# Second experts: input rows fetched in blocks of 32 by 32 and turned by VectorE

**Profile.** The page is one execution under the profiler, slowest core; times in us unless marked ns, Lnnn a source line. Parts: engine busy times, 40 slices in busy tenths (PEclk is TensorE's granted clock), DMA queues, the critical chain, the costliest instruction groups (busy, mean ns, idle before and its releaser), DMA issues.

```text
span 1029.0 us, 20776 instructions
## 1 busy us (share of the span) xinstructions
PE 866.9 (84%) x5592; PEld 788.1 (77%) x5592; DVE 691.9 (67%) x1816; ACT 494.6 (48%) x1115; POOL 505.1 (49%) x500
## 2 busy tenths in 40 slices
PE   5998995999993396599999999988999999999700
PEld 4887884899993395588888888877999999999700
DVE  6776884455551978999999999993444444444368
ACT  5576734677771572034444444443444444444365
POOL 2345561555553001548888878772455555545500
PEclk9998998999997556699999999997999999999955
DMA  6921025677661501011111111134776777777388
GB/s 191 408 76 35 30 76 156 204 208 210 211 209 53 134 1 42 13 40 42 55 40 54 49 46 36 39 121 130 211 208 208 213 214 210 213 206 206 106 239 251
DMA packets 172536, 138.68 MB, mean 135 GB/s; under 512 B 14382, under 2 KB 150284, under 8 KB 171212
## 3 DMA queue, kind: packets, MB, share of 16 engines
q1 hardware_dynamic: 159308, 110.94, 37.0%
q0 software_dynamic: 13184, 27.22, 7.7%
HBM read 90.80 MB, written 43.11 MB: 130 GB/s over the span
## 4 chain that ended last, share of the span: by engine, by line
PE 37%; DVE 16%; issue 7%; ACT 3%; DMA 3%; SPq 1%; DVEq 1%; POOLq 0%; POOL 0%; ACTq 0%; PEldq 0%
PE PS L661 12%; PE PS L651 12%; PE PS L701 4%; DVE ARENA L1601 4%; PE PS L722 4%; PE PS L723 2%; DVE XN L1642 2%; ACT XN_ROWS L793 2%; PE PS L642 1%; DVE B L1617 1%; DMA ARENA<-ybuf 1%; DMA ybuf<-ARENA,DST 1%; DVE WA L1663 1%; PE PS L492 1%; DVE X L1214 1%
## 5 line engine op out<-in xcount | busy, mean ns | idle before, releaser
L400 POOL DMA_INDIRECT ybuf<-ARENA,DST x220 | 210.6, 957 | 232.8 <-DVE ARENA L1526 120.7
L930 ACT ACTIVATE ARENA<-PS,ARENA 128x256 f32<-128x256 f32 x440 | 172.2, 474 | 168.2 <-PE PS L651 130.1
L661 PEld LDWEIGHTS PS<-XN,ARENA 128*128 128x128 f32 x1760 | 213.6, 192 | 5.7
L651 PE MATMUL PS<-ARENA,XN 128*128 128x256 f32 x880 | 212.1, 385 | 3.1 <-issue 1.8
L661 PE MATMUL PS<-XN,ARENA 128*128 128x128 f32 x1760 | 214.2, 275 | 0.0
L651 PEld LDWEIGHTS PS<-ARENA,XN 128*128 128x128 f32 x880 | 160.8, 193 | 23.1 <-issue 3.0
L722 PE MATMUL PS<-XN,TOEP 128*128 128x256 f32 x512 | 155.1, 385 | 6.1 <-DVE ARENA L1617 6.1
L1851 POOL TENSOR_TENSOR XN<-ARENA 128x1024 f32<-128x1024 f32 x48 | 93.7, 1977 | 114.1 <-ACT ARENA L997 114.1
L1859 POOL DMA_INDIRECT disp<-XN_ROWS,POS x128 | 126.8, 991 | 38.4 <-issue 36.5
L723 PEld LDWEIGHTS PS<-XN,TOEP 128*128 128x128 f32 x512 | 98.5, 192 | 13.6
L454 POOL DMA_INDIRECT disp<-XN_ROWS,POS x64 | 63.4, 990 | 83.8 <-DVE POS L1178 66.9
(11 more groups left out here) (234 smaller groups left out, 1396.9 us busy)
## 6 DMA issues: line engine op xcount, KB each, us to landing
XN<-in_L_ffn_w SPq DMA_DIRECT2D x142, 256.0 KB
XN<-in_L_ffn_W SPq DMA_DIRECT2D x78, 256.0 KB
ARENA<-disp SPq DMA_DIRECT2D x110, 130.0 KB, 2.3
disp<-XN SPq DMA_DIRECT2D x10, 1040.0 KB, 15.2
ARENA<-ybuf SPq DMA_DIRECT2D x32, 256.0 KB, 4.2
X<-in_L_attn_x SPq DMA_DIRECT2D x16, 256.0 KB, 3.9
ARENA<-ybuf SPq DMA_DIRECT2D x8, 512.0 KB, 7.2
ARENA<-XN_ROWS SPq DMA_DIRECT2D x16, 256.0 KB, 2.7
```

Source lines behind the costliest of these rows:

```text
L400: pool.indirect_dma_start(out=ybuf, out_offset=bass.IndirectOffsetOnAxis(ap=DST[:, q, h:h + 1], axis=0), in_=F_Y[q % 2][:, h, :], in_offse ...
L651: last = pe.matmul(PS[:, 2 + 2 * par + c // 2, (c % 2) * SLOT:(c % 2 + 1) * SLOT], F_W1[q][:, c * P:(c + 1) * P], F_X[par], start=True, st ...
L661: last = pe.matmul(PS[:, 6 + par, h * D:(h + 1) * D], F_H[par][:, c, h * P:(h + 1) * P], F_W2[q][:, c, :], start=(c == 0), stop=(c == FC - 1))
L930: last = nc.scalar.activation(F_H[par][:, c, :], PS[:, 2 + 2 * par + c // 2, (c % 2) * SLOT:(c % 2 + 1) * SLOT], func, bias=F_PAR[par][:, ...
```

**Timings so far.**

| What | Value |
|---|---|
| Time, median of 3 runs (lowest, highest) | 1032.03 us (1027.22, 1034.46) |
| Profiled execution, its own time | 1031.03 us |
| Span in the profile | 1029.0 us |
| TensorE matmul busy | 866.9 us (84%) |
| VectorE busy | 691.9 us (67%) |
| ScalarE busy | 494.6 us (48%) |
| GpSimd busy | 505.1 us (49%) |
| Packets of SyncE's DMA queue, share of 16 engines' span | 159308, 37.0% |
| Packets of GpSimd's DMA queue, share | 13184, 7.7% |

**Task.**

```python
x = L0_attn_x                                   # 32 x 256 x 128
...                                             # first layer: x = x + s * g
xn = _layernorm(x, axis=-1)
s = _L1_attn_ref(xn, ...)
g = _silu(_L1_ffn_ref(xn, ...))
x = x + s * g

def _L1_ffn_ref(x, gate_w, gate_b, w1, b1, w2, b2):
    flat = x.reshape(-1, D)                     # 8192 x 128
    logits = flat @ gate_w + gate_b
    topv, topi = lax.top_k(logits, 2)
    topw = jax.nn.softmax(topv)
    routing = jnp.zeros_like(logits).at[arange[:, None], topi].set(topw)
    def body(acc, params):                      # for each of the 8 experts
        W1e, b1e, W2e, b2e, we = params         # 128x512, 512, 512x128, 128
        h = jax.nn.gelu(flat @ W1e + b1e, approximate=False)
        return (acc + (h @ W2e + b2e) * we[:, None], None)
```

**Modification.** In the second layer the rows of a tile are fetched by four transfers, one for each group of 32 columns: the 32 columns of row 32n + j go to partition 32a + j, block n, in pieces of 128 bytes. A fifth transfer fetches the tags, 8 bytes a row. SyncE issues two of the four, ScalarE the other two and the tags, three tiles ahead of its Gelu. One VectorE instruction turns each 32 by 32 block into `F_X`; TensorE's transposes and VectorE's copy from PSUM are gone in this layer.

```diff
+        F_DW = [t4(HALVES * ROW) for _ in range(WB)]
+        F_D = [w.rearrange("p (h d) -> p h d", d=ROW) for w in F_DW]
+        F_T = [w[:, 0:SLOT].rearrange("p (n i) -> p n i", i=32) for w in F_DW]
+        F_TAG = [w[:, SLOT:].rearrange("p (h w) -> p h w", w=ROW - D) for w in F_DW]
...
+        def load_blocks(eng, t, q, parts):
+            blocks = disp[1][:, 0:D].rearrange("(n j) d -> j n d", j=32)
+            for a in parts:
+                eng.dma_start(F_T[q][32 * a:32 * (a + 1), :, :],
+                              blocks[:, bass.ds(t * (SLOT // 32), SLOT // 32), 32 * a:32 * (a + 1)]
+                              ).then_inc(rows_in[q], 16)
+        def load_tags(eng, t, q):
+            eng.dma_start(F_TAG[q], disp[1].rearrange("(t h p) d -> p (t h) d", h=HALVES, p=P)
+                          [:, bass.ds(t * HALVES, HALVES), D:ROW]).then_inc(rows_in[q], 16)
         def load_rows(sp, la, t, q):
-            at = t if la else sp.value_load(TR[0:1, bass.ds(t, 1)], min_val=0, max_val=E * REGION_TILES + E - 1)
+            if la:
+                load_blocks(sp, t, q, (0, 1))
+                return
...
             def turn(t, q, use):
+                if la:
+                    return
...
+            def load(t, q):
+                if not (isinstance(t, int) and t < WB):
+                    act.wait_ge(f.dst_steps, 3 * (t - WB + 1))
+                    act.wait_ge(f.xf_made, t + CREDIT - WB + 1)
+                load_tags(act, t, q)
+                load_blocks(act, t, q, (2, 3))
+            def fed(t, q, use):
+                hidden(t, q)
+                load(t + WB - 1, (q + WB - 1) % WB)
+            n = TILES[la]
             if la:
-                tile_rounds(act, 0, TILES[la], lambda t, q, use: hidden(t, q))
+                for t in range(WB - 1):
+                    load(t, t)
+                tile_rounds(act, 0, n - WB + 1, fed)
+                for t in range(n - WB + 1, n):
+                    hidden(t, t % WB)
                 return
...
-                v.wait_ge(rows_in[q], 16 * (LOADS_BEFORE[la][q] + use + 1))
+                v.wait_ge(rows_in[q], 16 * LOADS_BEFORE[la][q] + (80 if la else 16) * (use + 1))
...
-                    v.tensor_copy(F_X[par], ps).then_inc(f.xf_made, 1)
+                    v.transpose(F_X[par], F_T[q].rearrange("p n i -> p (n i)")).then_inc(f.xf_made, 1)
```

More of the change, by code:

```diff
@@ L304, in program @@
         F_W2 = [t8(FC, D) for _ in range(WB)]
-        F_D = [t4(HALVES, ROW) for _ in range(WB)]
+        F_DW = [t4(HALVES * ROW) for _ in range(WB)]
+        F_D = [w.rearrange("p (h d) -> p h d", d=ROW) for w in F_DW]
+        F_T = [w[:, 0:SLOT].rearrange("p (n i) -> p n i", i=32) for w in F_DW]
+        F_TAG = [w[:, SLOT:].rearrange("p (h w) -> p h w", w=ROW - D) for w in F_DW]
         F_C = [t4(HALVES) for _ in range(2)]
@@ L367, in sp_recurrence @@
             rounds(sp, 2, G - 2, load)
+        def load_blocks(eng, t, q, parts):
[7 more added lines that the diff above has]
+                          [:, bass.ds(t * HALVES, HALVES), D:ROW]).then_inc(rows_in[q], 16)
         def load_rows(sp, la, t, q):
-            at = t if la else sp.value_load(TR[0:1, bass.ds(t, 1)], min_val=0, max_val=E * REGION_TILES + E - 1)
+            if la:
+                load_blocks(sp, t, q, (0, 1))
+                return
+            at = sp.value_load(TR[0:1, bass.ds(t, 1)], min_val=0, max_val=E * REGION_TILES + E - 1)
             sp.dma_start(F_D[q], disp[la].rearrange("(t h p) d -> p (t h) d", h=HALVES, p=P)
@@ L633, in turn @@
             def turn(t, q, use):
+                if la:
+                    return
                 par = q % 2
[L635 to L638, removed]
+                pe.wait_ge(E0.scaled, t + 1)
                 pe.wait_ge(f.xf_made, t + 1)
-                rows = F_D[q][:, :, 0:D] if la else F_Z[par]
                 for h in range(HALVES):
-                    last = pe.transpose(PS[:, par, h * P:(h + 1) * P], rows[:, h, :], IDENT[:])
+                    last = pe.transpose(PS[:, par, h * P:(h + 1) * P], F_Z[par][:, h, :], IDENT[:])
                 last.then_inc(f.turned, 1)
@@ L942, in both @@
                 silu(t - 1, (q - 1) % WB)
-            if la:
-                tile_rounds(act, 0, TILES[la], lambda t, q, use: hidden(t, q))
+            def load(t, q):
[8 more added lines that the diff above has]
+            n = TILES[la]
+            if la:
+                for t in range(WB - 1):
[3 more added lines that the diff above has]
+                    hidden(t, t % WB)
                 return
-            n = TILES[0]
             for t in range(3):
@@ L1461, in destinations @@
                 kd.at(t)
-                v.wait_ge(rows_in[q], 16 * (LOADS_BEFORE[la][q] + use + 1))
+                v.wait_ge(rows_in[q], 16 * LOADS_BEFORE[la][q] + (80 if la else 16) * (use + 1))
                 if not (isinstance(t, int) and t < WB):
                     v.wait_ge((f.y_out0, f.y_out1)[q % 2], 16 * HALVES * (2 * use + q // 2 - 1))
-                number, first = F_D[q][:, :, D], F_D[q][:, :, D + 1]
+                tags = F_TAG[q] if la else F_D[q][:, :, D:ROW]
+                number, first = tags[:, :, 0], tags[:, :, 1]
                 if la == 0:
@@ L1489, in inputs @@
                 destinations(t, q, use)
-                v.wait_ge(f.turned, t + CREDIT + 1)
                 v.wait_ge(f.h_made, t + 1)
@@ L1494, in inputs @@
                 if la == 0:
+                    v.wait_ge(f.turned, t + CREDIT + 1)
                     v.tensor_scalar(F_X[par], ps, F_PAR[par][:, FC:FC + 1], F_PAR[par][:, FC + 1:FC + 2],
```

**Predicted.** TensorE was taken to set the pace in the second experts' stage, with DMA just under it: 1032 us less 15.6 for the transposes, plus 4.5 (2.5 start, 2 waits), gives 1021 us, range 1012 to 1056.

**Outcome.** The edit cost 1.0% of the run time.

The changed kernel takes 1041.86 us (median of 4 runs, 1039.63 to 1044.04), the kernel before 1031.67 us in the same comparison: a ratio of 1.0103, 95% interval 1.0058 to 1.0148. It is slower by 1%, where 1021 us was forecast.

What follows compares the result with a forecast made beforehand.

Steps and rivals of the forecast that it cites:

- Removing the transposes gives back up to 0.22 us a tile, 15.6 us: Second experts' stage, TensorE: 71 tiles each lose 0.22 us of transposes, if the next waiter is shorter than 3.51 us.
- A tile's packets need 3.1 us of the 16 engines, under 3.51, so DMA does not bind: Second experts' stage: a tile needs 49.6 us of engine time, 3.1 us over 16 engines, under 3.51 but not by much.
- the prediction's line: Packet cost by size, between 8.2 ns at 64 B and 28.6 ns at roughly 500 B: 11.2 ns for 128 B.
- 2 us for waits that come back: Second experts' stage: 2 us taken off the saving, as VectorE's chain leaves little slack at 3.51 us a tile.
- VectorE's chain from a result to the next input: Second experts' stage: this chain was said to leave little slack at 3.51 us a tile.
- 2.5 us for the start, since ScalarE loads only after the barrier: Start of the second experts' stage: 2.5 us taken off the saving, as the first tile waits for ScalarE's rows.
- one landing of 2.3 us: Start of the second experts' stage: the first tile waits about this long for rows that ScalarE loads after the barrier.
- The way to slower that was named: Second experts' stage: small packets cost 28.6 ns, a tile 4.66 us, kernel about 1098 us; slower by over 1%: chance 0.28.
- VectorE's turn of 32 by 32 blocks: Second experts' stage: VectorE was said only to swap its copy for a turn; no extra time was counted.

**Why the prediction was wrong.**

The main cause: with the rows cut into small packets, the scatter of a tile's results lands later, about 4.2 us after its issue, than the two result buffers and four lists of destinations allow, and a shorter tile allows less. VectorE's waits on it rose from 5.3 to 41.0 us, and the time from 1031.67 to 1041.86 us. With four result buffers and the transfers as changed, those waits are gone and the kernel takes 1016.19 us.

The step that failed: after the saving, the prediction took the time that a tile's packets keep the DMA engines busy for the only thing that could make TensorE wait, and put all other waits at 2 us without working them out. The path that it left out runs from a result through its scatter's landing to VectorE's next input. In the loop 23.9 us came back where 2 were counted, and with four result buffers, which take the landing out of this path, they are gone.

- "Removing the transposes gives back up to 0.22 us a tile, 15.6 us." Right in size: with four buffers a tile takes 3.51 us where it took 3.73, TensorE has no gap, and the loop is 15.4 us shorter than that of the kernel before with the same buffers. In the changed kernel itself single tiles ran at 3.5 us, but the mean was 3.88.
- "A tile's packets need 3.1 us of the 16 engines, under 3.51, so DMA does not bind." The number was near: 0.85 x 3.88 = 3.3 us were used, and a packet of ScalarE's queue took 12.0 ns on average, where the prediction's line, 11.2 ns for 128 B and 6 for a tag, gives about 9 for that mix (512 pieces, 256 tags and 48 for semaphores a tile). The conclusion failed. The engines had room: with four buffers they ran at 0.92, and in the loop no engine waited for a transfer. Throughput was the wrong test. What counts for the scatter is the time until it lands: 3.55 us were allowed at a tile of 3.73 us, and about 3.05 us would be at 3.51, by the chain of three tiles. The change lengthened the landing and shortened the allowance at once.
- "2 us for waits that come back." This is the term that was mis-sized. The loop grew by 280.2 - 271.9 = 8.3 us although 15.6 were taken out, so 23.9 us came back; against the loop measured with four buffers, 254.9 us, it is 25.3. The prediction named VectorE's chain from a result to the next input and left out that this chain runs through the scatter: the profile before had that wait already, 8 times.
- Small packets are not all of it. With the rows fetched whole, as before, but turned by VectorE, the loop was still 7.4 us longer than with four buffers: this much of the 25.3 us is there without small packets. The same bytes in 1280 pieces on SyncE's queue added 11.5 us.
- "2.5 us for the start, since ScalarE loads only after the barrier." Right in kind, too small: 9.1 us from the last multiplications to the first `hidden` instead of 5.0, so 4.05 us. ScalarE's first issue comes at 697.81, after its last work for the stage ahead, and VectorE's first instruction on the tags at 702.88, 5.1 us later, where one landing of 2.3 us was counted. With the rows fetched whole by ScalarE, in three issues and not nine, these are 4.75 us and the start is nearly as late (8.8 us), so the number of issues isn't the reason. With four buffers the sum closes: -15.6 + 4.05 = -11.55 us, measured -11.6 against the kernel before with the same buffers; that it fits so closely is luck, as the runs of each kernel spread by 6 us.
- The way to slower that was named, a small packet at the price of one of 500 B and about 1098 us, did not happen. The kernel got slower by another way.
- VectorE's turn of 32 by 32 blocks was harmless: 445 ns from SBUF, where the copy from PSUM took 424. With the rows fetched whole by SyncE, as before, but turned by VectorE and not by TensorE (the columns then are not where they belong), the kernel took 1020.42 us against 1028.99.

With all five transfers of a tile issued by SyncE the kernel took 1100.70 us, as SyncE needed 4.71 us a tile to issue. With three of the five moved to ScalarE, TensorE no longer waited for weights, but the scatter landed late. The Trainium skill, DMA: Bandwidth & Descriptors, Issuing engines are not separate DMA queues, says that transfers started by different engines run on the same 16 DMA engines and interleave. The same page of the Trainium skill, Rules for kernel authors, adds that spreading them saves only issue time. The two runs agree with this. The Trainium skill, DMA: Bandwidth & Descriptors, Anatomy of one DMA — SWDGE (gpsimd) path, puts most of a transfer's fixed cost in waiting until the target has confirmed the last byte. No run here splits the scatter's 4.2 us so.

What stays open: by what way small packets delay the scatter, by their number or by busier engines (0.75 with whole rows, 0.88 in pieces, 0.85 in the change); how the delay divides between the number of packets, their two sizes and the second hardware queue beyond what single runs gave (11.5 us of the loop for rows in 1280 pieces of 104 bytes on SyncE's queue alone, 1.75 us, within the noise, for whole rows on ScalarE's); whether the 7.4 us with whole rows are all the scatter's, as no run had whole rows and four buffers; and what the early landings took, since only scatters that were waited for show their end.

**What to carry to other kernels.**

Before adding DMA packets to a loop, look for every transfer in it whose landing somebody waits for, and take from the timeline how long it may take; the engines' share alone doesn't tell (0.92 cost nothing with four buffers, 0.85 went with 41 us of waits with two). Taking time out of a loop shortens that allowance, so a wait that shows only eight times before can be the next bound, as it was here. Two more result buffers were worth nothing in the kernel before (1027.81 us, ratio 1.0001) and about 23 us in the changed one (ratios 1.0103 without them and 0.9883 with them).

**What the runs showed of the hardware.**

Small packets were cheap in engine time: 12.0 ns each for 128 and 8 bytes and semaphores, beside 28.6 ns for about 500. They delayed another queue's transfers: a tile's rows in 1280 pieces instead of 256 brought the waits on GpSimd's scatter from 5.4 to 25.4 us, with no other queue added. And issuing has a pace of its own: SyncE's issues of 0.32 to 0.39 us followed each other at about 0.5 us, which made seven of them, with the value loads and waits between, 4.71 us.
